# A fused two-layer kernel: split operands in the mixing and in the switch's logits, the switch's input stored turned, its gate product on another engine, its masks in bf16

**Trace summary.** The page is one execution under the profiler, slowest core; times in us unless marked ns, Lnnn a source line. Parts: engine busy times, 40 slices in busy tenths (PEclk is TensorE's granted clock), DMA queues, the critical chain, the costliest instruction groups (busy, mean ns, idle before and its releaser), DMA issues. The chain is left out here.

```text
span 4346.2 us, 86233 instructions
## 1 busy us (share of the span) xinstructions
PE 3810.0 (88%) x26704; PEld 2782.6 (64%) x26704; DVE 2802.8 (64%) x5184; ACT 1910.7 (44%) x3689; POOL 1420.1 (33%) x1788
## 2 busy tenths in 40 slices
PE   8959999999968888879989989998887875999998
PEld 5534444444436776669988877886665654777776
DVE  8968877777745444244434446665676764788887
ACT  4527777777845444354621114443332322333333
POOL 5522222222214333200000002221544543677776
PEclk9969999999979999989999989999999997999999
DMA  6874554445233222132337744444333331111111
GB/s 224 280 183 81 90 90 83 85 84 88 59 105 112 91 95 94 62 107 91 106 119 237 232 157 136 143 143 152 109 101 92 103 96 51 44 53 53 53 53 51
DMA packets 399197, 476.82 MB, mean 110 GB/s; under 512 B 91793, under 2 KB 302353, under 8 KB 397906
## 3 DMA queue, kind: packets, MB, share of 16 engines
q1 hardware_dynamic: 396754, 464.82, 38.0%
q0 software_dynamic: 2176, 8.39, 0.6%
HBM read 269.60 MB, written 201.88 MB: 108 GB/s over the span
## 5 line engine op out<-in xcount | busy, mean ns | idle before, releaser
L706 ACT ACTIVATE at_pt<-at_st 128x512 f32<-128x512 f32 x1152 | 625.3, 596 | 216.0 <-PE at_st L621 201.7
L743 DVE TENSOR_REDUCE at_parts<-at_sm 128x8 f32<-128x1024 f32 x320 | 390.3, 1220 | 151.4 <-PE at_sm L604 98.2
L573 POOL TENSOR_SCALAR_AFFINE_SELECT at_pt<-at_pt 128x256 f32<-128x256 f32 x512 | 198.9, 406 | 717.2 <-ACT at_pt L706 717.2
L621 PEld LDWEIGHTS at_st<-at_qs,at_ks 64*128 64x128 f32 x1536 | 134.9, 191 | 378.6 <-ACT at_pt L706 335.9
L621 PE MATMUL at_st<-at_qs,at_ks 64*128 64x512 f32 (+3 forms) x1536 | 294.1, 421 | 77.0 <-ACT at_pt L706 52.9
L741 DVE TENSOR_REDUCE at_parts<-at_sm 128x2 f32<-128x1024 f32 x256 | 312.4, 1220 | 32.3 <-PE at_sm L597 28.7
L638 PE MATMUL at_o<-at_pt,at_vs 128*32 128x512 f32 (+3 forms) x3072 | 326.8, 514 | 0.7 <-ACT at_nmt L695 0.4
L597 PE MATMUL at_sm<-at_ks,at_qs 48*128 48x128 f32 (+3 forms) x2304 | 274.6, 326 | 42.7 <-DMA at_ks<-s_qk_parts 28.0
L2169 DVE SCALAR_TENSOR_TENSOR rt_acc<-rt_p_r,rt_gt,rt_acc 128x256 f32<-128x256 f32 x512 | 246.9, 482 | 87.1 <-PE rt_p_r L2040 70.1
L597 PEld LDWEIGHTS at_sm<-at_ks,at_qs 48*128 48x128 f32 x2304 | 199.2, 201 | 88.9 <-DVE at_parts L743 43.2
L1974 POOL TENSOR_SCALAR_AFFINE_SELECT rt_asb<-rt_asb 128x512 f32<-128x512 f32 x256 | 153.3, 635 | 311.2 <-ACT rt_asb L2115 311.2
(11 more groups left out here) (235 smaller groups left out, 8359.9 us busy)
## 6 DMA issues: line engine op xcount, KB each, us to landing
s_qk_parts<-pr_part_t SPq DMA_DIRECT2D x64, 512.0 KB, 5.0
s_ec_t<-di_ect SPq DMA_DIRECT2D x64, 512.0 KB, 2.7
mx_ect<-s_ec_t SPq DMA_DIRECT2D x64, 512.0 KB, 3.6
at_qs<-s_qk_parts SPq DMA_DIRECT2D x192, 128.0 KB, 4.2
at_ks<-s_qk_parts SPq DMA_DIRECT2D x192, 128.0 KB, 6.8
s_o_t<-at_ot SPq DMA_DIRECT2D x64, 256.0 KB, 2.2
mx_ot<-s_o_t SPq DMA_DIRECT2D x64, 256.0 KB, 3.8
s_v<-pm_vp SPq DMA_DIRECT2D x64, 256.0 KB, 2.2
```

Of the source, the lines that this page charges most:

```text
L621: mm = pe.matmul(st[(2 * n + par) % 3][:, at:at + w], ks[u][half(par, 64), r, j * P:j * P + P], qs[u][half(par, 64), r, q0:q0 + w], start= ...
L706: ac.activation(pt[n % NP][:, par], st[(2 * n + par) % 3][:, :], ACT.Exp, scale=DH ** -0.5) \
L743: ve.tensor_reduce(to[:, :, at:at + 3 * step_of + 1:step_of], sm[m % 2][:, :, :].rearrange("p a (x n) -> p a x n", n=P), AX.X, ALU.max).th ...
```

**Timings so far.**

| | us |
|---|---|
| time, median of 3 runs | 4353.93 (4353.8 to 4357.16) |
| the profiled execution's own time | 4347.8 |
| span of the profile | 4346.2 |
| TensorE busy | 3810.0 (88%) |
| VectorE busy | 2802.8 (64%) |
| ScalarE busy | 1910.7 (44%) |
| GpSimd busy | 1420.1 (33%) |
| mean granted TensorE clock | 0.955 of full speed |

**Task.**

```python
# layer 0, feed-forward: last step (m = 1024 slots, d = 256)
combine = softmax(logits.reshape(b, n, e * s), axis=-1)
out = einsum('bmd,bnm->bnd', eo, combine)
x = x + s * silu(out)
...
# layer 1, feed-forward ("switch"): D = 256, low rank 64, 16 blocks of 64
lr = xf @ m1                                         # (rows, 64)
mask_logits = einsum('bl,lxy->bxy', lr, m2) + mb     # (rows, 16, 64)
quant_mask = argmax(mask_logits, axis=-1)            # one of 64 in each block
mid = einsum('ai,aji->aj', xf, w1p[j, quant_mask])   # 16 values a row
res = einsum('ai,aij->aj', relu(mid), w2p[j, quant_mask]) + b2
x = x + s * silu(res)
```

**Patch.** In `mix_and_gate` the slot outputs and the combine weights are each split into a high f32r part (ScalarE copies) and the rest (VectorE subtracts), and TensorE makes three f32r products of each block in place of one in f32. `project_memory` stores its turned normalised input, and `switch` loads that in place of turning it on TensorE. The switch's low-rank vector is made twice, in the lower and upper 64 partitions; rows 0 to 63 hold the high part, rows 64 to 127 the rest, against m2 stacked twice, and a second product of 66 rows adds high part times rest of m2 and the bias. The masks `top`, `cand`, `pick` and the ramp become bf16, the gate product `sg` moves from VectorE to GpSimd, and the constants are loaded and split in stages with a semaphore each. In the attention the row that holds the maxima moves from 48 to 61, so that the products for the maxima take 61 rows in place of 48.

```diff


-ROWS = 3 * DH
+NM_ROW = 61
...
-                        at, of = 64 * par + ROWS + c, c * G + 2 * par
+                        at, of = 64 * par + NM_ROW + c, c * G + 2 * par
...
-                        mm = pe.matmul(sm[m % 2][:, par, at:at + w], qs[u][half(par, ROWS), r, i * P:i * P + P],
-                                       ks[u][half(par, ROWS), r, k0:k0 + w], start=x == 0 or kind == "rest",
+                        mm = pe.matmul(sm[m % 2][:, par, at:at + w], qs[u][half(par, NM_ROW), r, i * P:i * P + P],
+                                       ks[u][half(par, NM_ROW), r, k0:k0 + w], start=x == 0 or kind == "rest",
                                        stop=kind != "own", skip_group_check=True)
...
+        eos = ph.sb("eos", [P, 2, E, D + 2])
+        eor = ph.sb("eor", [P, 2, 2, E, D + 2], F32R)
         ect = ph.sb("ect", [P, 4, E, P])
+        ecr = ph.sb("ecr", [P, 2, 2, E, P], F32R)
...
-                sp.wait_ge(*mixed(t - 3))
+                sp.wait_ge(*ec_lo(t - 3))
                 sp.dma_start(ect[:, u], ec_t[t]).then_inc(tile_in[u].sem, 16)
...
+                pe.wait_ge(*eo_lo(b + 1))
+                pe.wait_ge(*ec_lo(t + 1))
                 pe.wait_ge(*ff_done(t - 1))
-                first = (b % 2) * E
                 for m in range(E):
-                    mm = pe.matmul(pc[u][:, 0:D + 1], ect[:, i % 4, m], eos[:, bass.ds(first + m, 1)].rearrange("p a d -> p (a d)"),
-                                   start=m == 0, stop=m == E - 1)
+                    for n, (p, q) in enumerate(((0, 0), (0, 1), (1, 0))):
+                        mm = pe.matmul(pc[u][:, 0:D + 2], ecr[:, u, p, m],
+                                       eor[:, bass.ds(b % 2, 1), q, m].rearrange("p a d -> p (a d)"),
+                                       start=m == 0 and n == 0, stop=m == E - 1 and n == 2)
                 mm.then_inc(mixed.sem, 1)
...
-            staggered(pe, ALL, [(3, project), (2, turn_back), (1, turn_and_mix)], TILES)
+            staggered(pe, ALL, [(8, project), (7, turn_back), (6, turn_and_mix)], TILES)
...
+
+            def eo_keep_hi(t, b, i):
+                if i == 0:
+                    ac.wait_ge(*eo_in(b + 1))
+                    ac.wait_ge(*mixed(b * TILES - TILES))
+                    v = bass.ds(b % 2, 1)
+                    ac.activation(eor[:, v, 0].rearrange("p a e d -> p (a e) d"), eos[:, v].rearrange("p a e d -> p (a e) d"),
+                                  ACT.Copy).then_inc(eo_hi.sem, 1)
+
+            def ec_keep_hi(t, b, i):
+                u = i % 2
+                ac.wait_ge(*tile_in[i % 4](quarter(b, i) + 1))
+                ac.wait_ge(*mixed(t - 1))
+                ac.activation(ecr[:, u, 0], ect[:, i % 4], ACT.Copy).then_inc(ec_hi.sem, 1)
+
             def copies(t, b, i):
                 u = i % 2
...
+            staggered(ac, ALL, [(0, eo_keep_hi), (5, ec_keep_hi), (7, copies)], TILES)

         @block.vector
         def _(ve):
+            ve.wait_ge(ones_set, 2)
+
+            def eo_keep_lo(t, b, i):
+                if i == 0:
+                    v = bass.ds(b % 2, 1)
+                    ve.wait_ge(*eo_hi(b + 1))
+                    ve.tensor_tensor(eor[:, v, 1].rearrange("p a e d -> p (a e) d"), eos[:, v].rearrange("p a e d -> p (a e) d"),
+                                     eor[:, v, 0].rearrange("p a e d -> p (a e) d"), ALU.subtract).then_inc(eo_lo.sem, 1)
+
+            def ec_keep_lo(t, b, i):
+                u = i % 2
+                ve.wait_ge(*ec_hi(t + 1))
+                ve.tensor_tensor(ecr[:, u, 1], ect[:, i % 4], ecr[:, u, 0], ALU.subtract).then_inc(ec_lo.sem, 1)
...

-            staggered(ve, ALL, [(3, gate_step), (1, divide)], TILES)
...
+            def store_turned(t, k, i):
+                sp.wait_ge(*turn_copied(t + 1))
+                sp.dma_start(xn_t[t], xT[:, i % 4, 0:2]).then_inc(xT_stored[i % 4].sem, 16)

...
-        m1s = ph.sb("m1s", [P, 2, Y])
-        m2s = ph.sb("m2s", [Y + 1, F])
+        m1s = ph.sb("m1s", [P, 2, 2 * Y])
+        m2s = ph.sb("m2s", [P, F])
+        mbs = ph.sb("mbs", [P, F])
+        mbr = ph.sb("mbr", [P, F], F32R)
+        m2r = ph.sb("m2r", [P, F], F32R)
+        m2l = ph.sb("m2l", [Y + 2, F], F32R)
...
-        rank = ph.sb("rank", [P, F])
-        xn = ph.sb("xn", [P, 2, D])
+        rank = ph.sb("rank", [P, F], BF16)
...
+        lrr = ph.sb("lrr", [P, 2, P], F32R)
+        lrb = ph.sb("lrb", [Y + 2, 2, P], F32R)
...
-        top = ph.sb("top", [P, F])
-        cand = ph.sb("cand", [P, F])
-        mx2 = ph.sb("mx2", [P, BLK])
-        pick = ph.sb("pick", [P, F])
+        top = ph.sb("top", [P, F], BF16)
+        cand = ph.sb("cand", [P, F], BF16)
+        mx2 = ph.sb("mx2", [P, BLK], BF16)
+        pick = ph.sb("pick", [P, F], BF16)
...
+        FIRST, CONSTS = 6, 2
+        starts = lambda t: isinstance(t, int) and t == 0
         PARTS = ((0, 0), (0, 1), (1, 0))

         @block.sync
         def _(sp):
-            for dst, src in ((ident[:, :], eye), (m1s[:, :, :], m1.rearrange("(c p) n -> p c n", p=P)),
-                             (m2s[0:Y, :], m2), (m2s[Y:Y + 1, :], mb),
-                             (w1s[:, :, :], w1.rearrange("(c p) n -> p c n", p=P)),
-                             (w2s[:, :, :], w2.rearrange("(c p) n -> p c n", p=P)),
-                             (b2s[:, :], b2.unsqueeze(0).broadcast_to((P, D))),
-                             (rank[:, :], ramp.broadcast_to((P, F)))):
-                sp.dma_start(dst, src).then_inc(const_in, 16)
+            m1_c = m1.rearrange("(c p) n -> p c n", p=P)
+            for dst, src in ((m1s[:, :, 0:Y], m1_c), (m1s[:, :, Y:2 * Y], m1_c), (m2s[0:Y, :], m2), (m2s[Y:2 * Y, :], m2),
+                             (mbs[Y:Y + 2, :], mb.broadcast_to((2, F))), (ident[:, :], eye)):
+                sp.dma_start(dst, src).then_inc(first_in, 16)
+            sp.dma_start(w1s[:, :, :], w1.rearrange("(c p) n -> p c n", p=P)).then_inc(w1_in, 16)
+            sp.dma_start(rank[:, :], ramp.broadcast_to((P, F))).then_inc(const_in, 16)
+            sp.dma_start(b2s[:, :], b2.unsqueeze(0).broadcast_to((P, D))).then_inc(const_in, 16)
+            sp.dma_start(w2s[:, :, :], w2.rearrange("(c p) n -> p c n", p=P)).then_inc(w2_in, 16)
             ph.give_credits(sp)

             def load_xn(t, k, u):
-                sp.wait_ge(*turned(t - 1))
-                sp.dma_start(xn[:, u], xn_d[t]).then_inc(xn_in[u].sem, 16)
+                sp.wait_ge(*lr_made(t - 1))
+                sp.wait_ge(*xn_lo(t - 1))
+                sp.dma_start(xnT[:, u], xn_t[t]).then_inc(xn_in[u].sem, 16)

             def load_xs(t, k, u):
...
+            gp.memset(lrb[Y:Y + 2, :, :].bitcast(F32), -1.0).then_inc(preset, 1)
+            gp.wait_ge(preset, 1)
             gp.wait_ge(const_in, CONSTS * 16)
-            gp.wait_ge(w_hi, 2)
-            gp.tensor_tensor(w1r[:, 1], w1s[:, :, :], w1r[:, 0], ALU.subtract).then_inc(w_lo, 1)
-            gp.tensor_tensor(w2r[:, 1], w2s[:, :, :], w2r[:, 0], ALU.subtract).then_inc(w_lo, 1)
...
+            def gate(t, k, u):
+                gp.wait_ge(*sigmoid_done(t + 1))
+                gp.wait_ge(*sf_done(t + 1))
+                gp.wait_ge(*x_done(t))
+                gp.tensor_tensor(sg[:, :], sf[:, :], gf[:, :], ALU.mult).then_inc(sg_done.sem, 1)
...
-            staggered(gp, ALL, [(5, scale), (2, rank_top), (1, rest_of_xn), (3, rest_of_h), (5, add_x)])
+            staggered(gp, ALL, [(5, scale), (2, rank_top), (1, rest_of_xn), (5, gate), (3, rest_of_h), (5, add_x)])
...
-            pe.wait_ge(const_in, CONSTS * 16)
+            pe.wait_ge(first_in, FIRST * 16)
             pe.wait_ge(preset, 1)
-            pe.wait_ge(w_lo, 2)
-
-            def turn(t, k, u):
+
+            def low_rank(t, k, u):
                 pe.wait_ge(*xn_in[u](k + 1))
-                pe.wait_ge(*lr_copied(t))
+                pe.wait_ge(*lr_lo(t))
                 for c in range(2):
-                    mm = pe.transpose(p_x[:, c], xn[:, u, c * P:c * P + P], ident[:, :])
-                mm.then_inc(turned.sem, 1)
-
-            def low_rank(t, k, u):
-                pe.wait_ge(*turn_copied(t + 1))
-                for c in range(2):
-                    mm = pe.matmul(p_x[0:Y, 2], m1s[:, c], xnT[:, u, c], start=c == 0, stop=c == 1)
+                    mm = pe.matmul(p_x[:, 0:P], m1s[:, c], xnT[:, u, c], start=c == 0, stop=c == 1)
                 mm.then_inc(lr_made.sem, 1)

             def hidden(t, k, u):
-                pe.wait_ge(*lr_copied(t + 1))
+                pe.wait_ge(*lr_lo(t + 1))
                 pe.wait_ge(*top_done(t))
+                if starts(t):
+                    pe.wait_ge(m2_lo, 2)
                 for n in range(0, F, 512):
-                    mm = pe.matmul(p_l[:, n:n + 512], lrT[:, u], m2s[:, n:n + 512], start=True, stop=True)
+                    pe.matmul(p_l[:, n:n + 512], lrr[:, u], m2r[:, n:n + 512], start=True, stop=False)
```

(125 more changed lines are left out.)

18 lines of the change are left out of this document (7 added, 11 removed).

**Estimate beforehand.** Mixing bound by TensorE; in the switch TensorE and the VectorE-GpSimd chain nearly level. Gains of 32 (mixing), 13 (masks) and 12 (switch's start) less 3 make 54 us, so 4300 us; 4255 to 4335 in 8 of 10 cases.

**Effect.** Faster: a run takes 0.84% less time than it did.

The changed kernel took 4318.59 us (median of 4 runs, 4307.91 to 4325.66) against 4353.86 us (4352.31 to 4357.16): a ratio of 0.9916, 95% interval 0.9893 to 0.9939. It is 35 us faster, inside the range of the prediction and 19 us short of its middle. The phases say how that number came about. From the first and last instruction of a tile of each phase (of the retrieval, its products `rt_p_g`), good to half a us, in the two profiled executions (span 4346.2 us and 4324.1 us).

A forecast was written before the change was run, and what follows sets the result against it.

The forecast's parts named there:

- the switch's loop: Switch, per tile: TensorE and the VectorE-GpSimd chain nearly level at 9.6 us; gain 0.2 us a tile, 13 us in all.
- the mixing: Mixing, bound by TensorE: 24 split matmuls replace 8 exact ones a tile, giving back 0.5 us a tile, 32 us.
- the start of the switch: Switch's start: staged loads of the constants let the first logits go about 12 us earlier.
- TensorE already ends by waiting for sw_h: Switch, TensorE: shorter logits and no turning bring nothing, since TensorE already waits for sw_h; no gain counted.
- the new logits: Switch, TensorE: the logits fall from 1.88 us to about 1.0, as four 512-column passes.
- removes almost nothing: Switch: taking sw_sg, 2.42 us, off VectorE gains almost nothing, since it runs beside sw_cand's 2.39 us.
- bf16 masks: Switch, VectorE: bf16 masks may shorten sw_pick; 0.2 us a tile allowed, 13 us in all.
- the strongest way to the other side: Switch: GpSimd, slower in bf16 and with the gate product, becomes the limit; tile 1.2 us longer, 77 us, ending at 4377 us.
- They stream the same columns: Attention: maxima in 61 rows stream the same columns, so the move of the row brings no gain.
- The transfer added to the projection: Projection: storing the turned input is one more 128 KB transfer; 3 us against.

**Why the prediction was right in its number and wrong in the switch.**

**Main cause.** The kernel became 35 us faster (4353.9 to 4318.6 us), and not some 75 us, because the switch's loop fell into a state in which TensorE runs every second hidden product (`sw_p_m`, the first large product of a tile) at a lowered clock. In the two traces, whose spans differ by 22 us, it gained in the mixing (24 us), at the switch's start (13.5 us), in the attention (6 us) and in the retrieval (7.5 us, though no line changed there); the switch's loop took 27 us back. With less to do (logits 1.2 us in place of 1.88, no turning of the input), TensorE waits up to 2.2 us before that product; its granted clock in such stretches is 0.90 to 0.93 on average, a mixture of its two levels, 1.2 and 2.4 GHz; the product takes 4.2 to 4.6 us in place of 3.07; and it stands at the head of the chain over two tiles (hidden product, second product, turning of h, ScalarE's copies, the rest of h, candidates, three VectorE passes) that sets the period: 10.23 us a tile in place of 9.45. Shown: with eight unread products put into the wait the kernel took 4278.1 us, and with the logits alone in f32 again 4280.6 us, both at a clock of 1.00 and 9.45 us a tile; and in two more traces of the changed loop, one with the maxima's row back at 48 and one with no edit, it ran at 9.45 us until the clock fell. The kernel before took 9.8 us a tile: at full clock the changed loop would have gained 0.36 us a tile, more than the 0.2 us forecast.

**Luck in the number.** The switch's loop missed its forecast by 40 us in the traces. The time still lay inside the range of 80 us, because 13 us came from the attention and the retrieval, where nothing was expected, and because the range was wide.

**Right: the mixing.** It was forecast to gain 32 us, the difference of 16 f32 records and 24 split products a tile. A tile fell from 5.00 to 4.40 us, which would be 38 us. But once in eight tiles, seven times in all, VectorE makes the rest of the slot outputs, 2.3 us, TensorE waits 1.3 us for the divided output behind it, and one step between sums is 7.2 us (eight tiles took 36.8 us, not 35.2); the first sum, now with more steps ahead of it, came 5 us later. 24 us were left.

**Right: the start of the switch.** 12 us forecast, 13.5 us up to the first h: the weights' rests moved from GpSimd (4.5 us each, one after the other) to VectorE (2.3 us each), and the logits wait for neither the last constant nor the rest of w2. The first maxima still start 1.6 us late, behind the rest of w2 on VectorE.

**Wrong: "TensorE already ends by waiting for sw_h", so less work there changes nothing.** The chain was the right one, and TensorE's wait did lie beside it. The step that failed is to take the durations of the products for fixed while the wait before them grows from at most 0.5 us to 2.2 us. The whole term of the switch's loop was forecast at 13 us of gain and measured as 27 us of loss in the traces. (Of its smaller figures, the tile of the kernel before was put at 9.6 us and took 9.8, and the new logits at 1.0 us and took 1.2.) The Trainium skill, TensorE: Matmul & The Clock Gate, section "HAM oscillation — how this bites in real kernels", describes a loop whose waits, there for DMA, throttle the engine, so that each round starts slow. These traces show the same pattern with waits of 2.2 us for VectorE, once in two tiles: 4.2 to 4.6 us against 3.07 on the same products.

**Wrong: moving the gate product "removes almost nothing".** The prediction had it hidden behind the candidates' product on GpSimd. Kept on VectorE, it does end with that one (2.18 us beside it, 0.42 alone), but some 0.28 us later, and the new low-rank rest (0.29 us) would stand behind it in place of fitting into the wait. With the product on VectorE and TensorE's wait filled with unread products, the kernel took 4298.8 us against 4278.1, 9.75 us a tile against 9.45; on the measure of the kernel before on each chip that is 16 us. Without the filling it was 4355.2 against 4319 us, because the longer chain also makes TensorE wait longer (2.60 us in place of 2.18) and the product behind the wait slower still (once in eight tiles 5.49 us). The Trainium skill, GPSIMD Engine Reference, section Specifications, says that its SBUF interfaces are shared with VectorE, with contention for VectorE instructions with two SBUF inputs; the two durations of this product agree.

**Wrong in the part, small in size: bf16 masks.** The pick was expected to become shorter and stayed at 1.22 us; GpSimd's candidates became shorter, 2.12 us in place of 2.39 (2.13 with the gate product back beside them). So the strongest way to the other side, that GpSimd is slower in bf16 and becomes the limit of the switch, did not happen: with its gate product in place the loop ran at 9.45 us whenever the clock was full. The Trainium skill, Advanced Engine Details and Errata, section 2x-1p Requirements, asks for unit step in the innermost dimension for the faster mode of 16-bit types, and one operand of the pick is a maximum spread over 64 columns; that agrees with the 1.22 us, and no run tested it.

**Not foreseen: the rows of the maxima.** "They stream the same columns" is true, yet the attention took 893 and 898 us with 48 rows and 882 to 888 us with 61. With 48 rows in the otherwise changed kernel the whole took 4331.8 us, 10 to 12 us more than the changed kernel by the ratios, with intervals that overlap. The transfer added to the projection, counted as 3 us against, cost nothing that shows (its own loop ran 411.3 us before and 411.5 after).

**Still open.** The retrieval, in which no line changed, took 627.4 us in the one trace of the kernel before and 617 to 623 us in the seven of the changed one and its variants; no run tells why. A few us between single traces can be the spread of executions: in 19 runs on another chip the kernel before took from 4341.7 us, at a mean granted clock of 0.957, to 4368.9 us, at 0.948. Open too is what decides the moment at which the clock falls. Waits of 1.47 to 1.59 us were passed at full clock eight times before one of 1.58 us was not, and at the start of the kernel with the filled wait one product ran in 3.08 us behind a wait of 2.21 us and the next in 4.62 us behind 1.77 us. The length of the wait just before a product is not the whole rule.

**What to carry to other kernels.**

An engine's wait off the critical path can still be load-bearing: before work is taken off TensorE in a loop where it already waits, look at how long the new wait will be and at the granted clock of that stretch, because products behind the wait may take half as long again. When a kernel with less work gets slower, compare the mean duration of an instruction that the diff did not touch (408 to 473 ns here) before looking at the ones it did. A step that runs on one engine beside a long GpSimd operation is priced by what must start when that operation ends, not by its own length.

**What the runs showed of the hardware that was not expected.**

- The loop had two periods with the same instructions, 9.45 us at clock 1.00 and 10.23 us at about 0.92. In two traces, once past the first four tiles, it ran in the first and passed to the second at the 13th and the 21st hidden product, after the longer of its waits had crept up to 1.6 us; in the third the fifth product was already slow. In none of the three did it come back. The kernels whose waits before the hidden product stayed at about 0.8 us and less did not fall, although each had one or more slow products in its first four tiles.
- Products over 61 rows of contraction in place of 48, same columns and same count, went with a mean granted clock in the attention of 0.97 in six traces, against 0.96 and 0.95 in the two with 48, and with 10 us less time. That it is the clock which makes the time was not tested by itself.
- Eight f32r products a tile that nobody reads, 1.1 us of TensorE, took about 40 us off the kernel.
